# Writing out the slot loops of a two-layer graph and expert kernel, filling their registers ahead, and reordering the second routing

## What was changed

The slots of both layers are written out for every engine, with no loop. ScalarE, TensorE and SyncE load all 42 table entries into registers ahead of the first slot. Offsets and semaphore counts are then constants. GpSimd scatters with offsets straight from `early` and no longer copies them to `dest`. In the second routing ScalarE takes out unit 1's sums ahead of unit 0's tokens, unit 3's ahead of unit 2's tokens, and unit 4's ahead of unit 3's turned tokens; VectorE does unit 1's ranks after unit 2's statistics; TensorE's turns, gate products and counts have other places between the products.

```diff
-        dest = sb("dest", [P, RING], i32)
+        dest = sb("dest", [P, 1], i32)
...
-            for s in range(LOOP_FROM):
-                peeled(s)
-            with engine.Fori(LOOP_FROM // UNROLL, LOOP_TO // UNROLL) as i:
-                if fetch is not None:
-                    held[0] = fetch(i * UNROLL)
-                for h in range(UNROLL):
-                    one(i * UNROLL + h, LOOP_FROM + h, LOOP_TO - UNROLL + h, i * (UNROLL // RING) + h // RING, h)
-            for s in range(LOOP_TO, MAIN + depth):
-                peeled(s)
+        def all_slots(table, kind, largest):
+
+            half = MAIN // 2
+            return window(table, kind, 0, 0, half, largest) + window(table, kind, half, 0, MAIN - half, largest)
+
+        def run_slots(step, depth, held=None):
+
+            for s in range(MAIN + depth):
+                step(s, s, s, s // RING, s % RING, held)
...
-                def settle(s, lo, i, h):
-
-                    pool.wait_ge(early_ready[l], s + 1)
-                    if lo >= RING:
-                        pool.wait_ge(row_out[l][h], 16 * i)
-                    G.tensor_tensor(dest[:, h:h + 1], early[:, bass.ds(s, 1)], fill_rows[:, 0:1].bitcast(i32),
-                                    ALU.add).then_inc(dest_ready[l], 1)
-
                 def step(s, lo, hi, i, h, _):
-
-
                     if live(lo, hi, 0):
-                        pool.wait_ge(dest_ready[l], s + 1)
+                        pool.wait_ge(early_ready[l], s + 1)
                         pool.wait_ge(out_ready[l], s + 1)
-                    if live(lo, hi, -1):
-                        settle(s + 1, lo + 1, *rounds(i, h, -1))
-                    if live(lo, hi, 0):
                         G.indirect_dma_start(
-                            out=expert_out, out_offset=bass.IndirectOffsetOnAxis(ap=dest[:, h:h + 1], axis=0),
+                            out=expert_out, out_offset=bass.IndirectOffsetOnAxis(ap=early[:, s:s + 1], axis=0),
                             in_=slot_out[:, h, :], in_offset=None, bounds_check=last_row,
                             oob_is_err=False).then_inc(row_out[l][h], 16)
...
-            run_slots(act, step0, DOWN, lambda s: window(slot_expert, ENG.Activation, s, -UP, UNROLL + UP, E - 1))
+            held = first_up_weights(0)
+            run_slots(step0, DOWN, held)
...
             aggregated_out(1, 0)
+            aggregated_out(1, 1)
             tokens_out(1, 0)
-            aggregated_out(1, 1)
             xnT_out(1, 0)
             tokens_out(1, 1)
             xnT_out(1, 1)
             aggregated_out(1, 2)
+            aggregated_out(1, 3)
             tokens_out(1, 2)
-            aggregated_out(1, 3)
             xnT_out(1, 2)
+            aggregated_out(1, 4)
             xnT_out(1, 3)
-            aggregated_out(1, 4)
             xnT_out(1, 4)
...
-            rank_unit(1, 1)
             residual(1, 2)
             statistics(1, 2)
+            rank_unit(1, 1)
...
-                run_slots(pe, step, DOWN, lambda s: window(slot_expert, ENG.PE, s, -DOWN, UNROLL - DOWN, E - 1))
+                run_slots(step, DOWN, all_slots(slot_expert, ENG.PE, E - 1))
...
             to_token_major(1, 1)
-            until1(39)
+            until1(40)
             turn_tokens(1, 0)
-            until1(40)
+            until1(42)
             gate_logits(1, 0)
-            until1(44)
+            until1(46)
             turn_tokens(1, 1)
-            until1(45)
+            until1(47)
+            count_ranks(1, 0)
+            until1(48)
             gate_logits(1, 1)
-            count_ranks(1, 0)
             until1(50)
             to_token_major(1, 2)
-            until1(52)
+            until1(56)
             count_ranks(1, 1)
-            until1(65)
+            until1(66)
+            to_token_major(1, 3)
+            until1(72)
             turn_tokens(1, 2)
-            to_token_major(1, 3)
-            until1(67)
+            until1(75)
             gate_logits(1, 2)
-            until1(76)
-            count_ranks(1, 2)
-            until1(77)
-            turn_tokens(1, 3)
-            until1(79)
-            gate_logits(1, 3)
             until1(80)
             to_token_major(1, 4)
+            count_ranks(1, 2)
+            turn_tokens(1, 3)
+            gate_logits(1, 3)
             count_ranks(1, 3)
             turn_tokens(1, 4)
             gate_logits(1, 4)
```

More of the change, by code:

```diff
@@ L79, in gnn_moe_gnn_moe_kernel @@
     UP, DOWN = 2, 4
-    UNROLL = 2 * RING
-    LOOP_FROM = -(-(DOWN + RING) // UNROLL) * UNROLL
-    LOOP_TO = MAIN // UNROLL * UNROLL
     FILTER_FROM, FILTER_TO = DOWN, MAIN - 1
@@ L277, in gnn_moe_gnn_moe_kernel @@
         early_ready = pair("early_ready")
-        dest_ready = pair("dest_ready")
         up_done = pair("up_done")
@@ L437, in step @@
                         sp.dma_start(slot_in[:, h, :],
-                                     dispatched[bass.ds(rows[0], P), :]).then_inc(row_in[l][h], 16)
+                                     dispatched[bass.ds(rows[s], P), :]).then_inc(row_in[l][h], 16)
                 sp.wait_ge(slots_known[l], 1)
@@ L442, in slots @@
                 more.append(is_beyond(sp))
-                run_slots(sp, step, 0, lambda s: window(slot_row, ENG.SP, s, 0, UNROLL, E * RUN - P))
+                run_slots(step, 0, all_slots(slot_row, ENG.SP, E * RUN - P))
                 for h in range(RING):
@@ L584, in return_rows @@
                 more.append(is_beyond(pool))
-                settle(0, 0, 0, 0)
-                run_slots(pool, step, 0)
+                run_slots(step, 0)
                 with pool.If(more[-1] > 0):
@@ L747, in first_up_weights @@
             def first_up_weights(l):
-                first = window(slot_expert, ENG.Activation, 0, 0, UP, E - 1)
+                half = MAIN // 2
+                held = window(slot_expert, ENG.Activation, 0, 0, half, E - 1)
                 for s in range(UP):
-                    up_weights(l, 0, s, first[s])
+                    up_weights(l, 0, s, held[s])
+                return held + window(slot_expert, ENG.Activation, half, 0, MAIN - half, E - 1)
             def row_to_send(s, lo, i, h):
@@ L766, in step0 @@
                         last = nc.scalar.activation(hidT[:, b, f * P:(f + 1) * P], bank[2 + b][:, f * P:(f + 1) * P],
-                                                    ACT.Relu, bias=b1T[:, f, bass.ds(experts[0], 1)])
+                                                    ACT.Relu, bias=b1T[:, f, bass.ds(experts[s - UP], 1)])
                     last.then_inc(hidT_ready[0], 1)
                 if live(lo, hi, -UP):
-                    up_weights(0, *rounds(i, h, -UP), experts[RING])
+                    up_weights(0, *rounds(i, h, -UP), experts[s + UP])
                 if lo >= FILTER_FROM and hi < FILTER_TO:
@@ L777, in _ @@
             more.append(is_beyond(act))
-            first_up_weights(0)
-            run_slots(act, step0, DOWN, lambda s: window(slot_expert, ENG.Activation, s, -UP, UNROLL + UP, E - 1))
+            held = first_up_weights(0)
+            run_slots(step0, DOWN, held)
             def one_more0(s, k):
@@ L839, in step1 @@
                 if live(lo, hi, -UP):
-                    up_weights(1, *rounds(i, h, -UP), experts[0])
+                    up_weights(1, *rounds(i, h, -UP), experts[s + UP])
             act.wait_ge(slots_known[1], 1)
@@ L844, in _ @@
             more.append(is_beyond(act))
-            first_up_weights(1)
-            run_slots(act, step1, DOWN, lambda s: window(slot_expert, ENG.Activation, s, UP, UNROLL + UP, E - 1))
+            held = first_up_weights(1)
+            run_slots(step1, DOWN, held)
             def one_more1(s, k):
@@ L1170, in _ @@
             more.append(is_beyond(dve))
-            run_slots(dve, step0, DOWN)
+            run_slots(step0, DOWN)
             beyond_main(dve, more, one_more0)
@@ L1281, in _ @@
             more.append(is_beyond(dve))
-            run_slots(dve, step1, UP)
+            run_slots(step1, UP)
             beyond_main(dve, more, one_more1)
@@ L1411, in step @@
                             last = T.matmul(bank[6 + b][:, 0:D], hidT[:, b, f * P:(f + 1) * P],
-                                            w_down[:, bass.ds(experts[0], 1), f, :],
+                                            w_down[:, bass.ds(experts[s - DOWN], 1), f, :],
                                             start=(f == 0), stop=(f == FH - 1))
```

## The computation

```python
x = x + elu(A_hat @ layernorm(x) @ w)                      # dense normalized adjacency
h = layernorm(x)
top2 = top_k(h @ gate_w + gate_b, 2)                       # expert layer 0
x = x + layernorm(x_moe + sum_k w_k * (relu(x_moe @ w1[e_k] + b1[e_k]) @ w2[e_k] + b2[e_k]))   # x_moe = h
x = x + relu(top350(tanh(adj * adj)) @ (tanh(layernorm(x) @ W_proj + b_proj) @ W_gcn) + b_gcn)
h = layernorm(x)                                           # expert layer 1
x = x + sum_k w_k * ((silu(h @ w1[e_k]) * (h @ w2[e_k])) @ w3[e_k])
```

## The kernel as it stood

| What | Value |
|---|---|
| Time, median of 3 | 477.81 us |
| Profiled execution's own time | 475.19 us |
| Its span | 473.3 us |
| TensorE / VectorE / GpSimd / ScalarE busy | 326.6 / 288.6 / 202.3 / 184.1 us |
| Granted TensorE clock, mean | 0.85 |
| Share of the DMA engines, 180 to 235 us / 370 to 460 us | 0.48 / 0.61 |

### Profiler output for the unedited kernel

How to read it: one execution, slowest core, us unless ns; L and a number is a source line. 1 busy time by engine, 2 the same in 40 slices (tenths; PEclk the granted TensorE clock), 3 DMA queues, 4 the chain that set the end, 5 groups by cost and what they waited for, 6 DMA issues and landing times. The chain is left out here.

```text
span 473.3 us, 8084 instructions
## 1 busy us (share of the span) xinstructions
PE 326.6 (69%) x1821; PEld 245.9 (52%) x1822; DVE 288.6 (61%) x1075; ACT 184.1 (39%) x393; POOL 202.3 (43%) x317
## 2 busy tenths in 40 slices
PE   3667999999620376777770699979791088888910
PEld 2545555578410365665660345435671088888910
DVE  1999893167887178878487870244678234444507
ACT  3769564165300167787470433012200123333400
POOL 3022021002777578777702330000757426666830
PEclk9989999999955599999865599979975569999965
DMA  8968530600118545554150055000118946666626
GB/s 289 357 274 303 190 130 0 175 5 13 56 51 132 120 136 153 160 159 134 43 179 1 1 172 183 1 0 1 56 43 250 191 148 220 223 223 228 204 92 189
DMA packets 50591, 64.91 MB, mean 137 GB/s; under 512 B 7332, under 2 KB 38481, under 8 KB 48512
## 3 DMA queue, kind: packets, MB, share of 16 engines
q1 hardware_dynamic: 31424, 38.51, 26.2%
q10 hardware_dynamic: 14400, 17.59, 12.5%
q0 software_dynamic: 4736, 8.47, 6.0%
HBM read 41.89 MB, written 12.94 MB: 116 GB/s over the span
## 5 line engine op out<-in xcount | busy, mean ns | idle before, releaser
L531 POOL DMA_INDIRECT dispatched<-xmoe,pos x64 | 62.3, 974 | 98.3 <-DVE pos L1017 80.0
L558 POOL DMA_INDIRECT expert_out<-slot_out,dest x84 | 86.4, 1029 | 19.2 <-issue 10.6
L1393 PE MATMUL bank<-adjT,xagg 128*128 128x256 f32 (+1 forms) x248 | 93.3, 518 | 1.4 <-ACT xagg L812 0.8
L1393 PEld LDWEIGHTS bank<-adjT,xagg 128*128 128x128 f32 x248 | 47.7, 204 | 28.3 <-issue 24.4
L1309 PEld LDWEIGHTS bank<-ident,region 128*128 128x128 f32 x256 | 33.4, 154 | 35.9 <-issue 35.3
L1309 PE MATMUL bank<-ident,region 128*128 128x128 f32 x256 | 38.3, 297 | 19.4 <-DVE adjT L917 12.6
L1422 PE MATMUL bank<-slotT,adjT 128*128 128x128 f32 x336 | 46.5, 283 | 0.0
L1411 PE MATMUL bank<-region,hbuf 128*128 x168 | 30.8, 309 | 18.0 <-ACT hbuf L766 13.8
L1430 PE MATMUL bank<-ident,slot_in 128*128 128x128 f32 x84 | 24.5, 291 | 26.8 <-DMA slot_in<-dispatched 26.8
L1422 PEld LDWEIGHTS bank<-slotT,adjT 128*128 128x128 f32 x336 | 42.8, 200 | 0.1
L1268 DVE TENSOR_TENSOR hbuf<-adjT,bank 128x256 f32<-128x256 f32 x42 | 17.7, 421 | 38.9 <-ACT adjT L838 37.5
(11 more groups left out here) (175 smaller groups left out, 513.9 us busy)
## 6 DMA issues: line engine op xcount, KB each, us to landing
region<-in_adj_dram SPq DMA_DIRECT2D x16, 1024.0 KB, 5.2
adjT<-region ACTq DMA_DIRECT2D x42, 256.0 KB
slot_in<-dispatched SPq DMA_DIRECT2D x84, 65.0 KB
region<-in_L_ffn_w_dram ACTq DMA_DIRECT2D x42, 128.0 KB
region<-in_L_ffn_w_dram SPq DMA_DIRECT2D x2, 2048.0 KB, 11.2
region<-expert_out SPq DMA_DIRECT2D x4, 512.0 KB, 5.6
adjT<-expert_out SPq DMA_DIRECT2D x4, 512.0 KB, 5.7
expert_out<-slot_out,dest POOLq DMA_INDIRECT x84
```

The lines of the kernel that those rows point to most:

```text
L531: G.indirect_dma_start(out=dispatched, out_offset=bass.IndirectOffsetOnAxis(ap=pos[:, k, t:t + 1], axis=0), in_=xmoe[:, t, :], in_offset=N ...
L558: G.indirect_dma_start(out=expert_out, out_offset=bass.IndirectOffsetOnAxis(ap=dest[:, h:h + 1], axis=0), in_=slot_out[:, h, :], in_offset ...
L1393: product = T.matmul(sum_bank(u), xagg[:, j, :], adjT[:, j, t0 * P:(t0 + n) * P], start=(j == 0), stop=last)
```

## Timing with the edit

Faster: a run takes 7.1% less time than it did.

The changed kernel takes 443.69 us (median of 4 runs, 443.47 to 445.09) against 478.03 us (4 runs, 477.33 to 479.2) for the one before: ratio 0.9286, 95% interval 0.9259 to 0.9312, 34.3 us less.

The account below looks back on a forecast made before the run. The prediction saw slot phases as chains with no engine always busy, standing still once in eight slots. Savings of 10 (first phase), 7 (second) and 6 (routing) made 23 us off 477.8: 454.8, given as 455 us, range 449 to 465.

Parts of the forecast that it names:

- filling registers inside the slots: Both slot phases: engines stand still once in eight slots, in the first where ScalarE fills ten registers, idle 2.70 us.
- GpSimd's copy of the destinations: Slot phases: the prediction listed this copy as taken out by the change and gave it no time of its own.
- the stops: First slot phase: ScalarE idle 2.70 us filling registers, TensorE then waiting 2.50 and 2.56 us for it, 13.47 us apart.
- all 42 registers could be filled unseen ahead of the first slot: Before each slot phase: filling all registers while the scattered rows are still on their way should be hidden.
- The prediction's other side: Slower case: filling outlasts the rows' arrival, or code fetching adds 0.3 us in each of 84 slots, 480 us; chance 0.04.
- five such stops make 13 us, of which I count 10, as VectorE and GpSimd are then close to full: First slot phase: eight slots fall from 13.47 to 10.8 us; five stops make 13 us, of which 10 count.
- The second slot phase: Layer 1's 42 slots: 1.8 us saved per eight slots, 4 to 5 times, less a little at the start: 7 us.
- The routing: Second routing: TensorE's 3.36 us wait for the second unit's sums goes and GpSimd's gap closes; 7 us at most, 6 taken.
- The start of the scatters: Second routing: the scatters, which end this stage, start some 4 us sooner.
- The gap of 3.0 us between scatters: Second routing: GpSimd's wait of 3.04 us for the third unit's places closes, counted as 3.0 us.

## Afterwards

### Why the direction was right and the time too high

**The main cause is a pair: filling registers inside the slots, which the prediction named, and GpSimd's copy of the destinations, which it priced at nothing. Together they are 21.5 of the 34 us.** With the slots written out, but their registers filled once in eight slots and the copy put back, the kernel took 465.2 us in place of 443.7 us. With the filling alone put back it took 465.9 us: ScalarE was idle 2.33 to 2.40 us at each filling of the first phase and TensorE 2.5 us behind it; the phase was 75.3 us in place of 58.3. So the stops are the filling's, as predicted. (The prediction spoke of ten registers; it is twelve.) What the filling is worth depends on the copy: 22.2 us with the copy gone, 9.3 us (465.2 to 455.9) while it stays. The loop is not needed for the stops, and the first phase with it was no longer than without (74.0 against 75.1 us). The kernels with something put back ran on other chips than the one that took 443.7 us, and there the kernel before took 474.0 and 476.0 us in place of 478.0; so a difference of 4 us or less from 443.7 us rests on the traces.

**That all 42 registers could be filled unseen ahead of the first slot held, barely.** SyncE's first read came 10.45 us after VectorE began the last of the tables, and only 1.2 us of that were a wait for the scattered rows. So at most some 9 us went into the filling, and the written-out code showed no fetching gap: in the second phase TensorE took 11.59 us for eight slots without a stop. The prediction's other side, filling that outlasts the rows or code that is fetched too slowly, did not come.

**The step that failed: "five such stops make 13 us, of which I count 10, as VectorE and GpSimd are then close to full".** This is the prediction's term for the first slot phase, and the phase gained 15.7 us in the trace. A slot went from 1.68 to 1.30 us, below the 1.35 us (10.8 / 8) that the prediction had as what remains without stops. Its reason for the deduction was GpSimd as loaded before, and the change unloads it. The copy of the destinations, which the prediction lists as removed, was priced at nothing. It is nothing beside the stops: with both back the kernel took 465.2 us, with the filling alone 465.9 us. Once the stops are gone it is dear: with the copy alone put back, 455.9 us against 443.7 us, a first phase of 66.4 us and 1.54 us a slot. Without its removal, this phase would have gained 74.0 - 66.4 = 7.6 us, less than the 10 predicted, and the way behind it would have lost 3.0 (31.1 against 28.1 us); with it, 15.7. A pair of costs that hide behind each other can't be priced one by one, each against the state before.

This step is not the whole of the miss. The sum fell 11.3 us short of the 34.3. The first phase is 5.7 of it, and with that alone put right the forecast would have been 449 us, at the edge of the range. The routing stretch is 3.9 more (9.9 against 6), and 2.8 is the difference between the profiled execution of the kernel before and its median; the rest of the trace takes 1.1 back. That the kernel with the copy took 455.9 us, next to the 455 forecast, is therefore luck: its first phase gained too little for the sum and its routing stretch too much.

Why the copy costs so much is shown by the rows. From the first scatter to the last GpSimd takes 68.5 us with the copy and 56.5 without. The copy's 0.18 to 0.24 us become 0.41 to 0.79 us in fourteen of the phase's slots, each time when VectorE is at work on a piece of the filter, and each of these copies ends 0.03 to 0.05 us behind the piece. That agrees with what the Trainium skill says in "SBUF — State Buffer", section "SBUF: two separate sides": VectorE with two SBUF inputs and a GpSimd operation that reads SBUF take turns at one pair of ports, and the later one is blocked for the whole of the earlier one's instruction. The filter piece has both inputs in SBUF and the copy reads SBUF. With eight cells for the destinations in place of four the kernel took 452.5 us and the phase 63.4 us; the copies hardly wait for a scatter in either trace, so what the cells gain stays open.

**The second slot phase was right:** 7 us forecast, 7.4 us in the trace (72.3 to 64.9). Filling once in eight slots puts 4.9 us of it back; with the copy as well the phase is 70.1 us, so some 2.2 us go with the loop.

**The routing was right in its mechanism, but its sum held a term that was not the order's:** 6 us forecast, 4.2 us measured (447.9 us with the whole old order), while the stretch shrank by 9.9 us between the two traces. The start of the scatters was forecast some 4 us sooner and came 4.4 us sooner (66.1 us into the stretch with the old order, 61.7 with the new). What carries it is the one line on ScalarE that takes out the second unit's sums before the first unit's tokens: with that alone put back, TensorE waited 3.37 us again and the kernel took 447.8 us; in the trace the stretch was 5.6 us longer. The rest of the new order added nothing that shows in the time. The gap of 3.0 us between scatters, which the prediction also counted, was not the order's to give: with the old order and written-out slots the wait is 0.59 us, where any two scatters have 0.30.

**What stays open.** The routing stretch shrank by 9.9 us between the two traces, and the order explains 4.9. Of the remaining 5.0, 3.5 lie in like instructions that ran at another granted clock, 0.50 to 0.79 in the kernel before and 0.69 to 1.00 in the one with the old order and written-out slots: they took 7.03 and 6.00 us in place of 5.39 and 4.13. Another 1.0 lies between the last scatter and the first slot. The kernel with filling and copy both back is still 10.8 us faster than the one before on its chip; take off the routing's 4.2 and 6.6 us are left, against 2.2 us of loop in the second phase and this 5.0 us. Whether the loop's timing makes the clock fall there was not tried. A late return of the clock does not need the loop: with the one line on ScalarE put back and written-out slots, twelve instructions behind the same wait took 7.85 us, at 0.50 and 0.73, in place of 5.32. The times of before spread with the clock: 473.3 us at a mean of 0.859 and 478.3 us at 0.837.

### What to carry to other kernels

Where one engine of a pipeline is idle at a fixed period with "issue" as its releaser, and the others wait for it, look for what its sequencer does there; values that are known before the pipeline starts are best loaded while it waits for its first data. After taking a stop out, price the pace anew on every engine as it will be after the change, short helper operations with the length that they have beside the other engines' work and not their shortest. And where an engine in program order serves several units, let what the next engine waits for go ahead of what nobody waits for. Two costs that may hide behind each other need four kernels: neither, each alone, and both.

### What the runs showed of the hardware

- A filling costs about 0.2 us a register on these sequencers: twelve on ScalarE go with 2.1 to 2.7 us of idle time (2.33 to 2.40 with the filling alone put back, 2.40 to 2.71 in the kernel before, 2.08 to 2.22 with filling and copy both back), and 42 on SyncE with at most 9 us (an estimate from 10.45 us less a wait of 1.2).
- A GpSimd operation on one column of 128 partitions took 0.18 to 0.24 us alone and 0.41 to 0.79 us in the first slot phase where VectorE was at work on an operation with two SBUF inputs; each of these ended 0.03 to 0.05 us behind VectorE's.
- Back-to-back indirect DMAs on GpSimd come 1.26 us apart in the routing and 1.30 us apart in the first slot phase (0.96 to 1.04 us each and 0.30 us between); they are what bounds the first slot phase now.
- After a wait of 3.4 us TensorE's next work ran at the lower of its two levels, 1.2 GHz, for a stretch that differed from kernel to kernel: the granted clock was 0.50 and then 0.79 in the 8 us behind the wait in one, 0.69 and 1.00 in another, and the same ten instructions took 7.03 and 5.39 us. After a wait of 2.5 us in the same two kernels one ran at 0.57 and the other at 1.00.
